# Graph layer kernel: messages scattered as float32 rows and summed with one float32 matmul per tile

## The chip, the cores and the metric

One core of a Trainium2 chip runs the kernel. The metric is the device time in microseconds (us) of one execution. The kernel before took 9566.17 us, the median of 3 runs (9565.15 to 9567.92). The profiled execution took 9570.72 us; its trace spans 9568.9 us.

## The reference

12500 nodes have 32 float32 features. 412500 edges (200000 drawn, the same reversed, and 12500 loops) come sorted by destination. Two message passing layers follow each other:

```python
diff = u[col] - u[row]                                  # row = src, col = dst
weighted_diff = weights[:, None] * diff
laplacian = jax.ops.segment_sum(weighted_diff, row, num_segments=u.shape[0])
...
h = jnp.maximum(_layernorm(x), 0.0);  x = x + _L0_gnn_ref(h, edge_weight, edge_index)
h = jnp.maximum(_layernorm(x), 0.0);  x = x + _L1_gnn_ref(h, ...)   # MLP, tensor product, segment_sum over dst
```

Layer 0 needs, for each source node, the sum of `weight * h[dst]` over its edges, and the sum of the weights. Edges are sorted by destination, so gathering `h[dst]` is local and summing by source is not.

## The kernel before

The program runs in stages with a barrier between them: "prepare", "layer0", "fold", "layer1", "result".

**Prepare** (lines 210 to 446) counts how many edges have their source in each block ("bin") of 128 nodes, and gives each bin a run of chunks of 512 rows (`SLOTS`) in the table `binned` in device memory. It also computes the normalised features `h1`. A row of `binned` (`PW` elements) holds one message. Rows that no edge fills must be zero: line 247 clears the last chunk of every bin with eight indirect DMAs, each of 128 rows of 64 slots (`HALF_ROWS`), from the tile `zeros`; line 585 clears the chunks that no bin uses, 11200 KB.

**Layer 0** (lines 500 to 692) runs over 202 groups of 2048 edges, each in four quarters of 4 tiles of 128 edges: 808 quarters. PE picks the rows `h[dst]` out of a window of 128 nodes with a one-hot matmul (three bf16 parts, line 572) and ranks the edges within their bins (lines 534 to 544). DVE multiplies by the weights (line 668) and works out each row's slot (line 670). The message is then split in three bf16 parts: ScalarE copies the first (609), DVE subtracts it (672), ScalarE copies the second (611), DVE subtracts again and writes the third (674). GpSimd (POOL) scatters 128 rows per indirect DMA, 4 per quarter, 3232 in all (line 687). It waits for the semaphores `where_ready` and `msg_ready`; the row buffer `load_b` has a slot for each of 8 quarters, and DVE waits on `sent[c]` before it writes one again. PE and ScalarE also run the edges' MLP here, for layer 1 (lines 560, 563, 597, 601).

**Fold** (lines 707 to 760) reads `binned` back in 114 groups of 8 chunks of 512 rows (line 716, two buffers) and adds each chunk into its bin's columns of `lap_ps` in PSUM. For each chunk DVE makes four one-hot tiles `low_oh0` from the node number in a row's last element (line 755, a ring of four chunks), and PE multiplies each with the rows, once for each of the three parts: 12 matmuls of 33 columns (line 738). Where in `lap_ps` they go is a register that PE's sequencer loads from the table `chunk_off` in front of each chunk (line 734). PE signals DVE with `low_read` after a chunk. After each 8 chunks PE waits for its own last matmul (line 742) and frees the buffer.

**Layer 1** gathers rows of `h2`, applies the tensor product and sums by destination. The change doesn't touch it.

Each engine runs its instructions in the order written; semaphores order the engines.

Of the kernel before, what the change touches and what calls it, by code (L numbers as in the profile page):

```python
# [5 lines left out]
P = 128  # L6
F = 32
MUL = 8
FW = F + 1
PARTS = 3  # L10
# [3 lines left out]
CT = 4  # L14
CH = TILES // CT
BC = 2 * CH
PW = PARTS * FW + 1
# [30 lines left out]
def gnn_program(nc, x, src_row, dst_row, src_col, dst_col, w_col, sh_col, radial,  # L48
# [27 lines left out]
    binned = table("binned", ((NCH + P) * SLOTS, PW), bf16)  # L76
# [6 lines left out]
    with whole:  # L83
# [25 lines left out]
        zeros = sb(whole, "zeros", [P, HALF_ROWS * PW // 2])  # L109
# [49 lines left out]
        with prep:  # L159
# [74 lines left out]
            def _(pool):  # L234
# [11 lines left out]
                for k in range(SLOTS // HALF_ROWS):  # L246
                    pool.indirect_dma_start(
                        binned.rearrange("(r q) f -> r (q f)", q=HALF_ROWS),
                        bass.IndirectOffsetOnAxis(ap=clear_i[:, k:k + 1], axis=0),
                        zeros[:].bitcast(bf16), None).then_inc(sent[k], 16)  # L250
# [208 lines left out]
        msg_made, part_made, left_made, link0 = sem("msg_made"), sem("part_made"), sem("left_made"), sem("link0")  # L459
# [5 lines left out]
        with lay0:  # L465
# [21 lines left out]
            msg = sb(lay0, "msg", [P, CT, FW])  # L487
            left = sb(lay0, "left", [P, CT, FW])
            load_b = sb(lay0, "load_b", [P, BC, CT, PW], bf16)
# [89 lines left out]
            def _(act):  # L579
                act.sem_inc(silu_done, 2)  # L580

                for s in range(2):
# [3 lines left out]
                              zeros[0:UNUSED, :].bitcast(bf16).unsqueeze(1).to_broadcast(  # L586
# [3 lines left out]
                with act.Fori(0, R) as r, act.Fori(0, G2) as g2:  # L590
                    i = r * G2 + g2
                    for c in range(BC):
# [14 lines left out]

                        act.wait_ge(msg_made, i * BC + c + 1)
                        nc.scalar.activation(load_b[:, c, :, 0:FW], msg[:], ACT.Copy).then_inc(part_made, 1)  # L609
                        act.wait_ge(left_made, i * BC + c + 1)  # L610
                        nc.scalar.activation(load_b[:, c, :, FW:2 * FW], left[:], ACT.Copy).then_inc(part_made, 1)
# [7 lines left out]
            def _(dve):  # L619
# [6 lines left out]
                with dve.Fori(0, R) as r, dve.Fori(0, G2) as g2:  # L626
# [9 lines left out]
                    for c in range(BC):  # L636
                        s, q = divmod(c, CH)
                        tiles = slice(q * CT, (q + 1) * CT)
                        if q == 0:
# [21 lines left out]
                        nc.vector.tensor_copy(load_b[:, c, :, PW - 1:PW], low_i[:, tiles].unsqueeze(2))  # L661
# [6 lines left out]
                        nc.vector.tensor_tensor(msg[:], picks, w_sb[:, s, tiles].unsqueeze(2).to_broadcast([P, CT, FW]),  # L668
                                                ALU.mult).then_inc(msg_made, 1)
                        nc.vector.tensor_tensor(where[:, c, :], slot[:], spare[:, tiles], ALU.add).then_inc(where_ready, 1)  # L670
                        dve.wait_ge(part_made, i * (2 * BC) + 2 * c + 1)
                        nc.vector.tensor_tensor(left[:], msg[:], load_b[:, c, :, 0:FW], ALU.subtract).then_inc(left_made, 1)
                        dve.wait_ge(part_made, i * (2 * BC) + 2 * c + 2)
# [465 lines left out]
```

## Time and profile before

| what | value |
|---|---|
| median of 3 runs | 9566.17 us |
| profiled execution | 9570.72 us |
| span of its trace | 9568.9 us |
| prepare and wait for data | 0 to 213.6 us |
| layer 0 | 213.6 to 4381.3 us |
| fold | 4398.05 to 5401.88 us |
| layer 1, from its first gather on | 5490.2 to 9568.9 us |

PE is TensorE's matmul, PEld its weight load, DVE is VectorE, ACT ScalarE, POOL GpSimd, SP SyncE. A float32 matmul stands in the trace as two loads and two matmuls. PEclk is the granted clock of TensorE as a share of 2.4 GHz: 0.50 is its level of 1.2 GHz. "Idle before" is the time for which an engine did nothing ahead of an instruction, with what ended it; "issue" means that no waiting is seen. Loads of registers, branches and semaphores aren't counted as busy. In a timeline like instructions in a row are merged: x12 are twelve.

### The profile page before, as it was taken

What the parts mean: (1) busy time and instruction counts of PE and PEld (TensorE: products, weight loads), DVE (VectorE), ACT (ScalarE), POOL (GpSimd) and SP (SyncE); (2) the same over time, 40 slices, a digit from 0 to 9 for tenths busy, and PEclk for the clock granted to TensorE, in tenths of its full rate; (3) what the DMA queues carried; (4) which work ended last, traced back from release to release, by engine and by line L of the source; (5) the groups of instructions that cost most, each with busy time, mean ns of one, the idle gap of its engine ahead of it and who ended that gap; (6) DMA issues with size and microseconds to landing.
All of it is one profiled execution on the core that took longest, in us unless ns stands there. A gap on an engine that the chain in (4) does not pass through costs nothing. (4 is left out here: it accounts for less than half of the span.)

```text
span 9568.9 us, 166386 instructions
## 1 busy us (share of the span) xinstructions
PE 7216.7 (75%) x42965; PEld 4626.6 (48%) x42966; DVE 6905.4 (72%) x21845; ACT 3445.2 (36%) x9819; POOL 6263.4 (65%) x6486
## 2 busy tenths in 40 slices
PE   2777877887877787784444388888888888888888
PEld 1333333333333333332333266666666666666666
DVE  5777777777777777775666577777777777777777
ACT  1222222222222222220000055555555555555555
POOL 1777777777777777772000077777777777777776
PEclk6666666666666666665555588888888888888888
DMA  4111111111111111112333422222222222222222
GB/s 154 52 50 52 52 50 52 52 50 53 52 50 52 52 50 53 52 50 75 92 92 93 81 48 42 42 44 44 44 44 44 44 44 44 44 43 42 43 44 47
DMA packets 733790, 528.31 MB, mean 55 GB/s; under 512 B 454380, under 2 KB 674801, under 8 KB 731041
## 3 DMA queue, kind: packets, MB, share of 16 engines
q1 hardware_dynamic: 493808, 259.71, 12.2%
q0 software_dynamic: 208000, 149.21, 7.6%
q10 hardware_dynamic: 31964, 119.18, 3.2%
q8 instruction: 8, 0.13, 0.0%
q14 instruction: 10, 0.08, 0.0%
HBM read 301.71 MB, written 227.90 MB: 55 GB/s over the span
## 5 line engine op out<-in xcount | busy, mean ns | idle before, releaser
L880 POOL DMA_INDIRECT hs<-h_tab,idx_sb x3232 | 3070.9, 950 | 2093.6 <-DMA base_sb<-base_f 1109.8
L687 POOL DMA_INDIRECT binned<-load_b,where x3232 | 3174.9, 982 | 1079.7 <-issue 945.5
L957 PE MATMUL paths_ps<-w_sb,hid_sb 65*128 65x256 f32 x6472 | 1773.9, 422 | 596.1 <-DVE parts L1078 594.0
L967 PE MATMUL acc_ps<-parts,onehot 128*128 128x248 f32 x6464 | 1792.9, 430 | 71.6 <-DVE parts L1078 71.6
L957 PEld LDWEIGHTS paths_ps<-w_sb,hid_sb 65*128 65x128 f32 x6472 | 1301.4, 208 | 1002.3 <-DVE parts L1078 817.3
L967 PEld LDWEIGHTS acc_ps<-parts,onehot 128*128 128x128 f32 x6464 | 1438.6, 223 | 319.4 <-DVE parts L1078 99.2
L910 ACT ACTIVATE scaled<-hs,sh_sb 128x32 f32<-128x32 f32 x3232 | 773.6, 310 | 1803.5 <-DMA hs<-h_tab,idx_sb 1790.2
L1061 DVE TENSOR_TENSOR prod<-paths_ps,scaled 128x256 f32<-128x256 f32 x2424 | 877.7, 418 | 322.6 <-ACT scaled L910 322.5
L917 ACT ACTIVATE dist<-iota_row,delta 128x128 f32<-128x128 f32 x3232 | 1020.1, 386 | 2.3 <-DVE delta L1042 2.3
L534 PEld LDWEIGHTS rank_ps<-in_bin,ones_b 128*128 128x128 bf16 x2424 | 254.7, 124 | 1561.5 <-DVE in_bin L651 1361.6
L534 PE MATMUL rank_ps<-in_bin,ones_b 128*128 128x294 bf16 (+2 forms) x2424 | 521.6, 348 | 562.4 <-DVE in_bin L651 562.4
L755 DVE TENSOR_SCALAR low_oh<-iota_b,feed 128x128 bf16<-128x128 bf16 x3648 | 676.0, 250 | 330.5 <-PE lap_ps L738 325.4
L738 PE MATMUL lap_ps<-feed,low_oh 128*128 128x33 bf16 x10944 | 473.8, 193 | 579.0 <-issue 377.1
L609 ACT ACTIVATE load_b<-msg 128x132 bf16<-128x132 f32 x808 | 257.5, 319 | 1805.5 <-DVE msg L668 1805.5
L563 PE MATMUL mlp_ps<-hid,w_bd 128*128 128x512 f32 x808 | 725.4, 995 | 0.0
L738 PEld LDWEIGHTS lap_ps<-feed,low_oh 128*128 128x128 bf16 x10944 | 378.9, 107 | 674.2 <-issue 674.2
L542 PE MATMUL rank_ps<-in_bin,ones_b 128*128 128x98 bf16 (+2 forms) x2424 | 495.3, 334 | 258.9 <-DVE slot_at L663 258.2
L663 DVE TENSOR_TENSOR slot_at<-rank_ps,in_bin 128x392 f32<-128x392 f32 x808 | 456.5, 565 | 300.1 <-PE rank_ps L537 288.5
L1048 DVE TENSOR_TENSOR vsh<-hs,sh_sb 128x96 f32<-128x96 f32 x808 | 211.8, 262 | 636.2 <-DMA hs<-h_tab,idx_sb 630.2
L655 DVE TENSOR_SCALAR pick<-rows_ps,node_col 128x512 bf16<-128x512 f32 x808 | 600.3, 743 | 0.0
L560 PE MATMUL mlp_ps<-rad_sb,w_bd 16*128 16x512 f32 x808 | 592.4, 823 | 0.0
L1071 DVE TENSOR_TENSOR parts<-paths_ps,scaled 128x512 f32<-128x512 f32 x808 | 548.6, 679 | 0.2 <-PE acc_ps L967 0.2
(178 smaller groups left out, 8805.8 us busy)
## 6 DMA issues: line engine op xcount, KB each, us to landing
hid_sb<-hidden SPq DMA_DIRECT2D x406, 256.0 KB
hidden<-hid ACTq DMA_DIRECT2D x202, 512.0 KB, 2.7
feed<-binned SPq DMA_DIRECT2D x114, 800.0 KB, 4.5
binned<-load_b,where POOLq DMA_INDIRECT x3232
hs<-h_tab,idx_sb POOLq DMA_INDIRECT x3232, 2.4
rad_sb<-in_radial_dram SPq DMA_DIRECT2D x202, 64.0 KB
binned<-zeros ACTq DMA_DIRECT2D x1, 11200.0 KB, 37.6
sh_sb<-in_sh_col_dram SPq DMA_DIRECT2D x203, 32.0 KB
```

Source lines behind the costliest of these rows:

```text
L534: nc.tensor.matmul(ranks[:, t + 1:CT, :], ones_b[:], in_bin[:, c % 2, t:t + 1, :].to_broadcast([P, CT - 1 - t, RM]), start=False, stop=Fal ...
L563: last = nc.tensor.matmul(mlp_ps[:, h, :], w2_bd[:], hid1[:, h, :], start=True, stop=True)
L655: nc.vector.tensor_scalar(pick[:, c % 2, :, :].rearrange("p t e -> p (t e)"), rows_ps[:, c % 2, :], node_col[:], None, ALU.is_equal).then_ ...
L687: pool.indirect_dma_start(binned, bass.IndirectOffsetOnAxis(ap=where[:, c, t:t + 1], axis=0), load_b[:, c, t, :], None).then_inc(sent[c], 16)
L738: last = nc.tensor.matmul(lap_ps[:, bass.ds(off, FW)], low_oh0[:, n % 4, t, :], feed[:, b, k, t, a * FW:(a + 1) * FW], start=False, stop=F ...
L755: last = nc.vector.tensor_scalar(low_oh0[:, n % 4, t, :], iota_b[:], feed[:, b, k, t, PW - 1:PW], None, ALU.is_equal)
L880: pool.indirect_dma_start(hs[:, s, t, :], None, h2_tab, bass.IndirectOffsetOnAxis(ap=idx_sb[:, s, t:t + 1], axis=0)).then_inc(got[c], 16)
L910: last = nc.scalar.activation(scaled[:, c % 2, t, MUL:MUL + F], hs[:, s, q * CT + t, :], ACT.Copy, scale=sh_sb[:, s, q * CT + t, 0:1])
L917: last = nc.scalar.activation(dist[:, t, :], iota_row[:], ACT.Square, bias=delta[:, s, q * CT + t:q * CT + t + 1])
L957: last = nc.tensor.matmul(paths_ps[:, c % 2, t, :], hid_sb[:, s, e:e + P], w3_sb[:], start=True, stop=True)
L967: last = nc.tensor.matmul(acc_ps[:, s, 0:RC], onehot[:, c % 2, t, :], parts[:, c % 2, t, :], start=(q == 0 and t == 0), stop=(q == CH - 1 ...
L1061: nc.vector.tensor_tensor(prod10[:, :, k, :].rearrange("p t (u w) -> p t u w", w=MUL), W[:, :, 3 * m2:4 * m2].rearrange("p t (u w) -> p t ...
```

## The change

A row of `binned` becomes 34 float32 numbers, 136 bytes, instead of 100 bf16 numbers, 200 bytes. The three-way split goes. The one-hot tiles of the fold and the comparison that makes them become float32, and one float32 matmul takes the place of three bf16 ones. The tile of zeros holds 64 rows of the new kind.

```diff
-PW = PARTS * FW + 1
+PW = FW + 1
...
-    binned = table("binned", ((NCH + P) * SLOTS, PW), bf16)
+    binned = table("binned", ((NCH + P) * SLOTS, PW))
...
-        zeros = sb(whole, "zeros", [P, HALF_ROWS * PW // 2])
+        zeros = sb(whole, "zeros", [P, HALF_ROWS * PW])
...
-            msg = sb(lay0, "msg", [P, CT, FW])
-            left = sb(lay0, "left", [P, CT, FW])
-            load_b = sb(lay0, "load_b", [P, BC, CT, PW], bf16)
+            load_f = sb(lay0, "load_f", [P, BC, CT, PW])
...
-                        act.wait_ge(msg_made, i * BC + c + 1)
-                        nc.scalar.activation(load_b[:, c, :, 0:FW], msg[:], ACT.Copy).then_inc(part_made, 1)
-                        act.wait_ge(left_made, i * BC + c + 1)
-                        nc.scalar.activation(load_b[:, c, :, FW:2 * FW], left[:], ACT.Copy).then_inc(part_made, 1)
...
-                        nc.vector.tensor_copy(load_b[:, c, :, PW - 1:PW], low_i[:, tiles].unsqueeze(2))
+                        nc.vector.tensor_copy(load_f[:, c, :, PW - 1:PW], low_i[:, tiles].unsqueeze(2))
...
-                        nc.vector.tensor_tensor(msg[:], picks, w_sb[:, s, tiles].unsqueeze(2).to_broadcast([P, CT, FW]),
-                                                ALU.mult).then_inc(msg_made, 1)
+                        nc.vector.tensor_tensor(load_f[:, c, :, 0:FW], picks, w_sb[:, s, tiles].unsqueeze(2).to_broadcast([P, CT, FW]),
+                                                ALU.mult).then_inc(msg_ready, 1)
                         nc.vector.tensor_tensor(where[:, c, :], slot[:], spare[:, tiles], ALU.add).then_inc(where_ready, 1)
-                        dve.wait_ge(part_made, i * (2 * BC) + 2 * c + 1)
-                        nc.vector.tensor_tensor(left[:], msg[:], load_b[:, c, :, 0:FW], ALU.subtract).then_inc(left_made, 1)
-                        dve.wait_ge(part_made, i * (2 * BC) + 2 * c + 2)
-                        nc.vector.tensor_tensor(load_b[:, c, :, 2 * FW:3 * FW], left[:], load_b[:, c, :, FW:2 * FW],
-                                                ALU.subtract).then_inc(msg_ready, 1)
...
-            feed = sb(fold, "feed", [P, RING, FEED, SK, PW], bf16)
-            low_oh0 = sb(fold, "low_oh0", [P, 4, SK, P], bf16)
+            feed = sb(fold, "feed", [P, RING, FEED, SK, PW])
+            low_oh0 = sb(fold, "low_oh0", [P, 4, SK, P])
...
                             for t in range(SK):
-                                for a in range(PARTS):
-                                    last = nc.tensor.matmul(lap_ps[:, bass.ds(off, FW)], low_oh0[:, n % 4, t, :],
-                                                            feed[:, b, k, t, a * FW:(a + 1) * FW],
-                                                            start=False, stop=False, skip_group_check=True)
+                                last = nc.tensor.matmul(lap_ps[:, bass.ds(off, FW)], low_oh0[:, n % 4, t, :],
+                                                        feed[:, b, k, t, 0:FW],
+                                                        start=False, stop=False, skip_group_check=True)
...
-                                last = nc.vector.tensor_scalar(low_oh0[:, n % 4, t, :], iota_b[:], feed[:, b, k, t, PW - 1:PW],
+                                last = nc.vector.tensor_scalar(low_oh0[:, n % 4, t, :], iota_row[:], feed[:, b, k, t, PW - 1:PW],
                                                                None, ALU.is_equal)
```

What stands in a row on PE in the fold, from the load of one chunk's offset to that of the next, before:

```order
L734 TENSOR_LOAD chunk_off
L734 ISA x2
L735 REGISTER_ALU
L738 ISA [waits low_ready]
L738 MATMUL lap_ps<-feed,low_oh 128x33 x12
L734 ISA
L734 TENSOR_LOAD chunk_off
```

and after the change (its line numbers are lower by 12):

```order
L722 TENSOR_LOAD chunk_off
L722 ISA x2
L723 REGISTER_ALU
L725 ISA [waits low_ready]
L725 MATMUL lap_ps<-feed,low_oh 128x33 x4
L722 ISA
L722 TENSOR_LOAD chunk_off
```

The wait and the work on registers are the same; 12 matmuls are now 4, and they are float32.

On DVE, the end of a quarter group of layer 0 and the start of the next, before:

```order
L663 TENSOR_TENSOR slot_at<-rank_ps,in_bin 128x392 [waits ranked]
L665 TENSOR_REDUCE slot<-slot_at 128x4 [waits rank_read]
L634 REGISTER_ALU
L668 TENSOR_TENSOR msg<-pick_ps,w_sb 128x132 [waits picked,link0]
L670 TENSOR_TENSOR where<-slot,spare 128x4
L672 TENSOR_TENSOR left<-msg,load_b 128x132 [waits part_made]
L674 TENSOR_TENSOR load_b<-left,load_b 128x4x33 [waits part_made]
L651 TENSOR_TENSOR in_bin<-iota,bin_no 128x392
```

and after:

```order
L656 TENSOR_TENSOR slot_at<-rank_ps,in_bin 128x392 [waits ranked]
L658 TENSOR_REDUCE slot<-slot_at 128x4 [waits rank_read]
L627 REGISTER_ALU
L661 TENSOR_TENSOR load_f<-pick_ps,w_sb 128x4x33 [waits picked,link0]
L663 TENSOR_TENSOR where<-slot,spare 128x4
L644 TENSOR_TENSOR in_bin<-iota,bin_no 128x392
```

The two subtractions and their two waits for ScalarE are gone; the multiply itself writes the row.

## Rows read from the trace of the kernel before

**Rows 1.** Stages: stretch, its us, busy us (xinstructions) by engine, clock, DMA.

```profile
213.60:4381.30 4167.70, 3301.90 (x18584) 1468.53 (x18584) 3017.25 (x8888) 1185.32 (x2524) 3174.91 (x3232) 0.63 0.18 51
4398.05:5401.88 1003.83, 473.78 (x10944) 378.87 (x10944) 675.15 (x3644) 0.00 (x0) 0.00 (x0) 0.50 0.32 92
5490.20:9568.90 4078.70, 3399.97 (x12959) 2744.47 (x12958) 3071.22 (x9097) 2227.55 (x7274) 3070.91 (x3232) 0.88 0.24 44
```

**Rows 2.** Line 687, scatters: ns min/median/max; waits before: us, times.

```profile
L687 POOL DMA_INDIRECT binned<-load_b,where x3232: 954/958/1362, 220.6 to 4380.4; - x191
  issue: 945.5, 3099
  DVE load_b L674: 101.5, 26
```

**Rows 3.** Timeline, layer 0's start: start us, us, engine, line, [idle <-releaser].

```profile
218.10 0.29 DVE L668 TENSOR_TENSOR msg<-pick_ps,w_sb 128x132 f32<-128x132 f32 x1
...
219.46 0.30 DVE L674 TENSOR_TENSOR load_b<-left,load_b 128x132 bf16<-128x132 f32 x1 [0.38 <-ACT load_b L611]
...
220.58 0.96 POOL L687 DMA_INDIRECT binned<-load_b,where  x1 [93.85 <-DVE load_b L674]
```

**Rows 4.** Line 247, the clearing scatters: duration ns min/median/max.

```profile
L247 POOL DMA_INDIRECT binned<-zeros,clear_i x8: 950/953/4032, 112.1 to 125.8; - x8
```

**Rows 5.** Timeline of the fold, PE and PEld: one chunk per row.

```profile
4794.81 0.52 PE L738 MATMUL lap_ps<-feed,low_oh 128*128 128x33 bf16 x12 [1.13 <-DVE low_oh L755]
...
4800.75 0.52 PE L738 MATMUL lap_ps<-feed,low_oh 128*128 128x33 bf16 x12 [0.47 <-issue]
...
4803.85 0.52 PE L738 MATMUL lap_ps<-feed,low_oh 128*128 128x33 bf16 x12 [1.56 <-DVE low_oh L755]
...
4800.74 0.41 PEld L738 LDWEIGHTS lap_ps<-feed,low_oh 128*128 128x128 bf16 x12 [0.57 <-issue]
```

**Rows 6.** Line 734, the offset's load on PE's sequencer, 4799.8 to 4800.4 us.

```profile
L734 PEldq TENSOR_LOAD <-chunk_off x1: 299/299/299, 4799.9 to 4799.9; - x1
```

**Rows 7.** Timeline of the fold, DVE: first 32 comparisons; one chunk later.

```profile
4397.18 5.30 DVE L755 TENSOR_SCALAR low_oh<-iota_b,feed 128x128 bf16<-128x128 bf16 x32 [5.11 <-DMA feed<-binned]
...
4800.32 0.74 DVE L755 TENSOR_SCALAR low_oh<-iota_b,feed 128x128 bf16<-128x128 bf16 x4 [0.28 <-PE lap_ps L738]
```

**Rows 8.** Timeline of line 528: three float32 loads, all eight, the matmuls.

```profile
178.92 0.71 PEld L528 LDWEIGHTS rank_ps<-base_slot,ident 128*128 128x128 f32 x3 [40.33 <-issue]
...
178.92 1.78 PEld L528 LDWEIGHTS rank_ps<-base_slot,ident 128*128 128x128 f32 x8 [40.33 <-issue]
...
178.95 2.00 PE L528 MATMUL rank_ps<-base_slot,ident 128*128 128x98 f32 x8 [40.28 <-PEq L159]
```

**Rows 9.** Timeline of line 312, a float32 matmul of one column.

```profile
107.42 0.58 PE L312 MATMUL count_ps<-counts,upper 128*128 128x1 f32 x2 [1.34 <-DVE chunks_w L382]
```

**Rows 10.** Timeline of preparing, DVE: float32 comparisons of 128x128.

```profile
6.63 0.28 DVE L332 TENSOR_SCALAR ident<-iota_row,iota_col 128x128 f32<-128x128 f32 x1
6.83 0.28 DVE L333 TENSOR_SCALAR strict_f<-iota_row,iota_col 128x128 f32<-128x128 f32 x1
```

**Rows 11.** Before layer 0: stretches; DVE's wait; second clear's KB, us to landing.

```profile
112.00:144.00 32.00, 2.73 (x6) 0.99 (x4) 31.37 (x30) 11.95 (x5) 12.54 (x8) 0.50 0.91 371
144.00:178.90 34.90, 0.00 (x0) 0.00 (x0) 0.01 (x1) 0.00 (x0) 0.00 (x0) 0.50 0.43 160
...
DVE node_col L642 <- DMA win_sb<-h_tab: 34.2, 1, 34.2
...
binned<-zeros ACTq DMA_DIRECT2D x1, 11200.0 KB, 37.6
```

**Rows 12.** A stretch of layer 1's start, dense float32 matmuls.

```profile
5474.00:5496.00 22.00, 17.58 (x73) 14.84 (x71) 3.99 (x6) 3.80 (x7) 4.57 (x5) 0.50 0.39 105
```

**Rows 13.** Timeline, line 563: two float32 loads, fast clock, slow clock.

```profile
4201.51 0.30 PEld L563 LDWEIGHTS mlp_ps<-hid,w_bd 128*128 128x128 f32 x2 [0.33 <-issue]
...
4216.48 0.50 PEld L563 LDWEIGHTS mlp_ps<-hid,w_bd 128*128 128x128 f32 x2 [0.44 <-issue]
```

More of the change, by code:

```diff
@@ L249, in _ @@
                         bass.IndirectOffsetOnAxis(ap=clear_i[:, k:k + 1], axis=0),
-                        zeros[:].bitcast(bf16), None).then_inc(sent[k], 16)
+                        zeros[:], None).then_inc(sent[k], 16)
                 for k in range(SLOTS // HALF_ROWS):
@@ L458, in gnn_program @@
         stored = [sem("stored0"), sem("stored1")]
-        msg_made, part_made, left_made, link0 = sem("msg_made"), sem("part_made"), sem("left_made"), sem("link0")
+        link0 = sem("link0")
         unused_clear = sem("unused_clear")
@@ L585, in _ @@
                 act.dma_start(binned[bass.ds(used * SLOTS, UNUSED * SLOTS), :].rearrange("(p k q) f -> p k (q f)", p=UNUSED, q=HALF_ROWS),
-                              zeros[0:UNUSED, :].bitcast(bf16).unsqueeze(1).to_broadcast(
+                              zeros[0:UNUSED, :].unsqueeze(1).to_broadcast(
                                   [UNUSED, SLOTS // HALF_ROWS, HALF_ROWS * PW])).then_inc(unused_clear, 16)
@@ L688, in _ @@
                                 binned, bass.IndirectOffsetOnAxis(ap=where[:, c, t:t + 1], axis=0),
-                                load_b[:, c, t, :], None).then_inc(sent[c], 16)
+                                load_f[:, c, t, :], None).then_inc(sent[c], 16)
                 for c in range(BC):
```

## The prediction

> **What bounds the kernel now.** I read the busy time by stage first, then who is waited for inside each stage, then the one stage that the change rebuilds, instruction by instruction.
>
> The stages are: preparing and a wait for data (to 213.6 us), then [rows 1] layer 0 (4167.7 us), the fold of the binned rows (1003.8 us) and layer 1 (4078.7 us). The change touches all but the last.
>
> In layer 0, PE has 3302 us of work, DVE 3017 and POOL 3175, so busy time alone doesn't say which engine bounds it. The rows of POOL do [rows 2]: its 3232 scatters take 0.958 us each (median), and in front of 3099 of them stand 945.5 us that wait for nobody, 0.305 us each, the time from one scatter to the next. Only 101.5 us wait for DVE's last part, and 93.8 of those are the wait for the first message. 3175 of work and some 985 of issue are the 4160 us from the first scatter to the last. Layer 0 is bound by how fast POOL issues scatters.
>
> In the fold, per 8 chunks of 512 rows, PE and DVE hand one-hot tiles to each other. 12 matmuls of one chunk take 0.52 us, then PE stands idle for about 0.47 us, and the next chunk starts 0.99 us after the last [rows 5]. DVE waits for PE in front of each chunk's four comparisons (0.28 us) and is four chunks ahead [rows 7]. So PE's side sets the pace, but not its array: the idle time is put down to issue. In the window that begins just after a chunk's first matmul, PE's sequencer already loads the next chunk's column offset, 299 ns from 4799.9 us [rows 6], while the array works: the chunk before the one at 4800.75 began 0.99 us earlier, at 4799.76, and its 12 matmuls end at 4800.28. The sequencer runs ahead of the array, and its own loop (load the offset, work out addresses, wait, issue) is the 0.99 us; the array's work lies hidden under it. After every 8 chunks PE waits for its own last matmul before it frees the buffer; there the idle time is 1.13 us, or 1.56 at the loop's end [rows 5]. A group of 8 is 1003.83/114 = 8.81 us [rows 1].
>
> **The change, part by part.**
>
> *Layer 0.* Per quarter group (808 of them) go two ScalarE copies and two DVE subtractions; the message is written by one DVE multiply. The chain from the multiply at 218.10 us to the end of the last part at 219.76 [rows 3] is on the path only once, before the first scatter: about -1 us. Everywhere else POOL doesn't wait for it. Scatters stay 3232, of 136 bytes a row instead of 200. Does POOL issue them faster? The clearing scatters write 12800 bytes a row and take 0.953 us (median) against 0.958 for 200 bytes [rows 2, 4], so I take no gain; the bounds are -79 us (3175 us less 3232 x 0.958, all of POOL's stretched scatters gone because DVE does less) and +32 us (0.01 us on each, twice the difference between those two row sizes). DVE and ScalarE get slack that nobody needs.
>
> *Clears before layer 0.* A row of zeros falls from 200 to 136 bytes. The eight clearing scatters move 8 x 128 x 12800 = 13.1 MB, now 8.9: 4.2 MB fewer at the 371 GB/s of that stretch is 11 us [rows 11]. From 144 to 178.9 us all engines stand; but their DMA share is only 0.43 there, and part of that wait is the node table's write, which doesn't get shorter. The second clear is 11200 KB and lands in 37.6 us; DVE waits 34.2 us for a window that is behind it [rows 11]. 7616 KB at the same rate are 12 us fewer. I take -10 and -11; the bounds are 0 and -25 together.
>
> *The fold, DVE.* The comparisons turn from bf16 to float32. Float32 comparisons of the same shape start 0.20 us apart [rows 10], those of bf16 5.30/32 = 0.166 [rows 7]. Four are 0.80 us instead of 0.66, with the 0.28 us from PE's release 1.08. What hides them is PE's 1.71 us a chunk, worked out next: I count nothing. If that cover is gone (PE stays at 0.99), they cost up to 0.09 us a chunk, 80 us.
>
> *The fold, PE.* Of 12 bf16 matmuls per chunk 4 float32 ones are left, which the trace records as two weight loads and two matmuls each: 8 pairs. The nearest rows are the four float32 matmuls L528 ahead of layer 0 (128x128 weights, 98 columns): 3 loads take 0.71 us and 8 take 1.78, so (1.78-0.71)/5 = 0.214 us from load to load [rows 8]. Is that the load or the 98 columns? L312 has one column, and its two pairs still take 0.58 us [rows 9]; and the 8 pairs with 98 columns end at 180.95, 2.03 us after the first load began, only 0.32 more than 8 x 0.214. So the load is the limit and 33 columns hide under it. Of bf16 loads 12 take 0.41 us [rows 5], 0.034 each: the kernel trades 12 x 0.034 for 8 x 0.214 = 1.71 us. That is more than the sequencer's 0.99, so the array becomes the bound, and the sequencer's loop is hidden under it. A group of 8 chunks is 64 x 0.214 + 0.21 (the tail: a third of the way from 0.58 - 2 x 0.214 = 0.15 for one column to 0.32 for 98) = 13.91 us, and then the same idle time of (1.13+1.56)/2 = 1.345 us, since PE still waits for its own last matmul there. 114 x 13.91 + 113 x 1.345 = 1738 us, against 1003.8: **+734 us**. The feed's DMAs get smaller (544 KB instead of 800) and have longer; they hide.
>
> Here a rule of the Trainium skill bears on the price. "TensorE: Matmul & The Clock Gate", section "LDWEIGHTS (loading the stationary operand)", gives a load's time by its columns alone, their number over 1.2 GHz. By it, as an estimate, a load of 128 columns is 0.107 us, 8 are 0.86, under the sequencer's 0.99. The row of this case shows 0.214 us, twice that; the rule is the second rival below, with a small chance.
>
> *Sum.* 734 - 10 - 11 - 1 = +712 us on the profiled execution. That one took 9570.7 us (span 9568.9), the median of the runs is 9566.2, 4.5 lower: 9566.2 + 712 = **10278 us**.
>
> **Rivals.**
>
> 1. *The clock rises.* The whole fold runs at a granted clock of 0.50, the 1.2 GHz level [rows 1]. If the array, now loaded all the time, gets 2.4 GHz, two loads take 0.30 us instead of 0.50 [rows 13], the pace halves to about 0.107, 8 pairs are 0.86 us, and the sequencer's 0.99 us is the bound again. Only the last chunk of each group is longer: 0.86 + 0.2 instead of 0.52, +0.54 x 114 = 61 us. 61 - 22 = +39: 9605 us (up to 80 more if DVE's comparisons then bind). For it: layer 1, with PE busy for 3400 of 4079 us, has 0.88. Against it: between 5474 and 5496 us PE is busy 17.6 of 22 us with float32 matmuls, its weight loads 14.8, and the clock stays at 0.50 [rows 12]. That stretch, 128x125 weights and at most 128 columns, is the nearest to the new fold. The same page of the Trainium skill, "TensorE: Matmul & The Clock Gate", section "Part 1: The HAM clock gate", says that the slow clock is the default and that activity releases it. By that rule this trace agrees in layer 1 and doesn't in those 22 us. Chance 0.06.
>
> 2. *The load is cheap when few columns stream (other side).* Place: the fold's weight loads. If the 0.214 us came from the pair and not from the load, the array would stay under the sequencer's 0.99 us. The point is 0.99/8 = 0.124 us per pair; under it the fold costs nothing but tails, and at the bf16 price of 0.034 a group is as long as before. Then only the 22 us of the other terms remain: 9544 us, faster. At 0.107 a pair it would be rival 1's 9605. L312 speaks against it: one column, same pace. Chance 0.04 for both.
>
> 3. *The sequencer doesn't run ahead.* If the offset's load waits for a longer queue, idle time of 0.47 us comes on top of each chunk's 1.71 + 0.21: 2.39 x 912 + 114 x (1.345 - 0.47) = 2280 us, +1276 - 22: 10820 us. The offset's load that starts under the array's work [rows 6] speaks against it, but it shows a queue of 0.4 us, not 1.7. Chance 0.05.
>
> That the change doesn't do what it says (still 12 matmuls) is excluded by the order of PE's instructions, in which 4 stand per chunk.
>
> **How the numbers follow.** Forecast 0.84, rivals 0.06, 0.04 and 0.05, other 0.01. The forecast's own bounds: layer 0 -79 to +32, clears from -4 more to +21 (nothing gained), the tail and idle time of a group 0.3 us less to 0.6 more (-34 to +68, since the last matmul's release may take longer), the pair 0.213 to 0.216 (-7 to +15). They won't all fall on one side: 10190 to 10390 us. That leaves out some 0.15 for the rivals, so it stands as the range. Under 0.2% (19 us) two versions of this kernel can't be told apart. Faster: rival 2 at its cheap end, 0.03. Same: 0.01. Slower: 0.96.
>
> **What would show it.** Layer 0: scatters still about 0.958 us with 0.30 between them, from some 20 us earlier on. Fold: PE idle inside a group gone, weight loads 8 per chunk at 0.214 us and busy nearly all the time, DVE waiting 0.9 us per chunk for PE, clock 0.50, length about 1738 us. Layer 1 unchanged at 4079. The forecast is wrong if the fold's clock is near 1, if a chunk is under 1.2 us or over 2.2, or if POOL's time from scatter to scatter moves from 1.263 us.

## The result: 7.4% slower, and where the time went

| | median | range | runs |
|---|---|---|---|
| before | 9565.66 us | 9564.75 to 9567.92 | 4 |
| after | 10265.22 us | 10261.62 to 10290.79 | 4 |

The ratio is 1.074, with a 95% interval of 1.0727 to 1.0752. The profiled execution of after took 10290.79 us (span 10289.0), the longest of its four. Medians differ by 699.6 us, spans by 720.1 us.

The stages of after, as [rows 1] has them of before (with preparing as its first row; columns as there):

```profile
0.00:198.73 198.73, 35.01 (x451) 28.12 (x453) 104.49 (x197) 25.03 (x12) 16.69 (x23) 0.68 0.40 141
198.73:4369.25 4170.52, 3278.75 (x18560) 1479.45 (x18558) 2533.06 (x7256) 682.91 (x907) 3186.23 (x3232) 0.64 0.17 45
4385.28:6115.97 1730.69, 1579.84 (x7296) 1564.94 (x7296) 795.64 (x3644) 0.00 (x0) 0.00 (x0) 0.50 0.13 36
6205.78:10288.95 4083.17, 3401.80 (x12953) 2744.69 (x12952) 3069.91 (x9097) 2227.65 (x7274) 3075.60 (x3232) 0.88 0.23 44
```

The second row is from the first scatter to the end of the last. The scatters begin 21.9 us earlier (198.73 instead of 220.58 [rows 3]). The fold is 1730.7 us instead of 1003.8, +726.9, and is nearly the whole result. In it PE's weight loads are busy for 1565 of 1731 us, where it was 379 of 1004. The granted clock is 0.50 through it, as before.

Timeline of after's fold, PE, PEld and DVE, the rows that answer to [rows 5] and [rows 7]:

```profile
4810.73 13.86 PE L725 MATMUL lap_ps<-feed,low_oh 128*128 128x33 f32 x64 [1.51 <-DVE low_oh L742]
4825.75 13.86 PE L725 MATMUL lap_ps<-feed,low_oh 128*128 128x33 f32 x64 [1.16 <-DVE low_oh L742]
...
4810.73 13.73 PEld L725 LDWEIGHTS lap_ps<-feed,low_oh 128*128 128x128 f32 x64 [1.64 <-issue]
...
4800.73 0.87 DVE L742 TENSOR_SCALAR low_oh<-iota_row,feed 128x128 f32<-128x128 f32 x4 [0.83 <-PE lap_ps L725]
```

Before, one row of PE was one chunk with 0.47 us of idle time ahead. Now one row is a whole group of 8 chunks: no idle time is left inside, and 64 loads in 13.73 us are 0.2145 each. The sequencer's loop is hidden, DVE waits 0.83 us per chunk, and the only gaps are the two kinds that stood at the groups' ends before. The trace names DVE as releaser of those gaps because a chunk's first matmul waits for it; but DVE works four chunks ahead and had made the tiles of the chunk at 4810.73 over 5 us earlier.

Layer 0 of after, its scatters and who waits (us, times), answering to [rows 2], and the second clear and the wait behind it, answering to [rows 11]:

```profile
L675 POOL DMA_INDIRECT binned<-load_f,where x3232: 955/962/1362, 198.7 to 4368.3; - x191
...
  issue: 982.2, 3224
  DVE where L663: 72.1, 8
...
  DVE load_f L654: 1296.8, 734
...
binned<-zeros ACTq DMA_DIRECT2D x1, 7616.0 KB, 26.5
...
DVE node_col L635 <- DMA win_sb<-h_tab: 25.7, 1, 25.7
```

POOL still issues without a pause. The slack went to DVE, which now waits 1297 us in front of line 654 until scatters have landed and their buffer is free.

### The profile page after: what moved, and what is told of

It is laid out like the page before. It is cut to its first block and busy times, and to the rows that moved or that the text cites. A ratio compares the mean times of both kernels' runs of the same rounds, so it can differ in the third digit from the quotient of the medians.

```text
span 10289.0 us, 155858 instructions
## 1 busy us (share of the span) xinstructions
PE 8309.8 (81%) x39317; PEld 5829.6 (57%) x39318; DVE 6544.4 (64%) x20229; ACT 2943.6 (29%) x8203; POOL 6278.5 (61%) x6486
## 5 line engine op out<-in xcount | busy, mean ns | idle before, releaser
L675 POOL DMA_INDIRECT binned<-load_f,where x3232 | 3186.2, 986 | 1054.3 <-issue 982.2
L725 PE MATMUL lap_ps<-feed,low_oh 128*128 128x33 f32 x7296 | 1579.8, 402 | 203.4 <-DVE low_oh L742 203.4
L725 PEld LDWEIGHTS lap_ps<-feed,low_oh 128*128 128x128 f32 x7296 | 1564.9, 332 | 218.8 <-issue 218.8
L742 DVE TENSOR_SCALAR low_oh<-iota_row,feed 128x128 f32<-128x128 f32 x3648 | 796.6, 282 | 933.4 <-PE lap_ps L725 929.1
L654 DVE CAST load_f<-low_i 128x4 f32<-128x4 int32 x808 | 155.5, 192 | 1310.6 <-DMA binned<-load_f,where 1296.8
L532 PEld LDWEIGHTS rank_ps<-in_bin,ones_b 128*128 128x128 bf16 x2424 | 271.1, 126 | 1152.9 <-issue 671.2
L595 ACT ACTIVATE hid<-mlp_ps,b_col 128x512 f32<-128x512 f32 x404 | 277.6, 687 | 1772.3 <-PE mlp_ps L558 1772.1
L599 ACT ACTIVATE hid<-mlp_ps,b_col 128x512 f32<-128x512 f32 x404 | 277.7, 687 | 1600.6 <-PE mlp_ps L561 1600.6
L558 PE MATMUL mlp_ps<-rad_sb,w_bd 16*128 16x512 f32 x808 | 682.3, 940 | 0.0
L540 PEld LDWEIGHTS rank_ps<-in_bin,ones_b 128*128 128x128 bf16 x2424 | 157.8, 114 | 801.9 <-DVE slot_at L656 801.5
```

Source lines behind the costliest of these rows:

```text
L540: nc.tensor.matmul(ranks[:, 0:t, :], ones_b[:], in_bin[:, c % 2, t:t + 1, :].to_broadcast([P, t, RM]), start=False, stop=False, skip_group ...
L558: last = nc.tensor.matmul(mlp_ps[:, h, :], w1_bd[:], rad_sb[:, s, h * 512:(h + 1) * 512], start=True, stop=True)
L675: pool.indirect_dma_start(binned, bass.IndirectOffsetOnAxis(ap=where[:, c, t:t + 1], axis=0), load_f[:, c, t, :], None).then_inc(sent[c], 16)
L725: last = nc.tensor.matmul(lap_ps[:, bass.ds(off, FW)], low_oh0[:, n % 4, t, :], feed[:, b, k, t, 0:FW], start=False, stop=False, skip_grou ...
L742: last = nc.vector.tensor_scalar(low_oh0[:, n % 4, t, :], iota_row[:], feed[:, b, k, t, PW - 1:PW], None, ALU.is_equal)
```

## The experiments

All are timed against runs of the kernel before on the same chip. There were three chips: `a_one_col`, `a_half_load`, `a_fixed` and `a_wide` ran on the first (the kernel before had a median of 9580.1 us there), `b_multi`, `s_split`, `f_zero2` and `f_zero3` on the second (9570.9), `a_rows200` and the three with `_nock` in their names on the third (9571.5). The edits below are shortened: names in front of `matmul`, waits and lines that only follow from those shown are left out.

### 1. Does the weight load set the pace, or the columns that stream?

`a_one_col` streams one column:

```diff
-  matmul(lap_ps[:, bass.ds(off, FW)], low_oh0[:, n % 4, t, :], feed[:, b, k, t, 0:FW], ...)
+  matmul(lap_ps[:, bass.ds(off, 1)],  low_oh0[:, n % 4, t, :], feed[:, b, k, t, 0:1], ...)
```

> The changed kernel, with one moving column instead of 33 in every matmul of the fold (32 of 33 message columns are not summed). Theory, the weight load sets the pace: load to load stays 0.21 us, only the tail of a group of 8 chunks gets shorter (0.15 instead of 0.21 us), 7 us in all: fold about 1724 us, whole about 10258 us. Rival, the streaming of columns sets the pace: with one column a chunk falls under the 0.99 us of the sequencer's loop, fold about 1065 us, whole about 9600 us. The granted clock stays 0.50 either way.

Measured 10285.8 us, ratio 1.0733 (1.0715 to 1.0751). Its fold, and a group:

```profile
4387.41:6112.42 1725.01, 1574.13 (x7296) 1564.93 (x7296) 795.58 (x3644) 0.00 (x0) 0.00 (x0) 0.50 0.13 36
...
4826.45 13.81 PE L725 MATMUL lap_ps<-feed,low_oh 128*128 128x1 f32 x64 [1.15 <-DVE low_oh L742]
```

32 of 33 columns gone take 5.7 us off the fold's 1730.7. They cost nothing but the tail: 13.81 us per group instead of 13.86.

`a_half_load` keeps the 33 columns and loads half of the one-hot tile:

```diff
-  matmul(lap_ps[:, bass.ds(off, FW)],    low_oh0[:, n % 4, t, :],    ...)
+  matmul(lap_ps[0:64, bass.ds(off, FW)], low_oh0[:, n % 4, t, 0:64], ...)
```

> The changed kernel, with 64 of the 128 one-hot columns as weights in the fold (the other 64 rows of every window are not summed). Theory, a float32 load costs by its columns: 0.107 us each, 8 are 0.86 us, less than the sequencer's loop of 0.99 us, so the fold is 1003.8 us and some 61 us of tails, 1065 us, whole about 9600 us, with idle time in front of each chunk again. Rival, the load costs a fixed 0.213 us whatever its columns: fold stays 1731 us, whole 10265 us.

Measured 9594.4 us, ratio 1.0015 (1.0005 to 1.0024). Its fold, and a group of PE and of PEld:

```profile
4386.13:5422.25 1036.12, 885.10 (x7296) 843.43 (x7296) 794.22 (x3644) 0.00 (x0) 0.00 (x0) 0.50 0.22 60
...
4823.22 7.81 PE L725 MATMUL lap_ps<-feed,low_oh 128*64 128x33 f32 x64 [1.54 <-DVE low_oh L742]
...
4823.22 7.68 PEld L725 LDWEIGHTS lap_ps<-feed,low_oh 128*64 128x64 f32 x64 [1.67 <-issue]
```

With half the columns in each load nearly all of the extra 727 us is gone: 32 are left. The price goes by the columns loaded. A group is 7.81 us, 0.976 per chunk. 8 x 0.107 would be 0.86, so something else holds it back again. Shorter stretches of the timeline part the chunks; the loads of two chunks, and the four comparisons that DVE makes beside the second:

```profile
4824.16 0.93 PEld L725 LDWEIGHTS lap_ps<-feed,low_oh 128*64 128x64 f32 x8
4825.15 0.93 PEld L725 LDWEIGHTS lap_ps<-feed,low_oh 128*64 128x64 f32 x8
...
4825.26 0.87 DVE L742 TENSOR_SCALAR low_oh<-iota_row,feed 128x128 f32<-128x128 f32 x4
```

Here the next chunk begins 0.99 us after the last, the pace of [rows 5], and DVE's four comparisons fill only 0.87 us of that. So DVE isn't what holds the chunks back; the sequencer's loop is what is left, and `f_zero3` below shows it at work once more. My 61 us of tails on top of 1003.8 were too many.

### 2. Is the sequencer hidden?

`a_fixed` takes the offset's load away (all chunks are added into one place):

```diff
-  off = pe.value_load(chunk_off[0:1, bass.ds(j * (RING * FEED) + n, 1)], ...)
+  off = 0
```

> The changed kernel, with a constant column offset in the fold, so PE's sequencer loads none (all chunks are added into the same 33 columns). Theory, the sequencer's loop is hidden under the loads inside a group and stands open only at a group's end, where PE waits for its own last matmul: 64 pairs stay 13.86 us, the idle time of 1.10 to 1.55 us after each group gets 0.3 us (the load alone) to 0.8 us (its address work too) shorter: fold 34 to 90 us shorter, whole 10175 to 10231 us. Rival 3 of the prediction in weak form (the sequencer holds back every chunk): more than 0.3 us per chunk gone, over 270 us.

Measured 10190.7 us, ratio 1.0635 (1.0617 to 1.0653), 95 us under `a_one_col` on the same chip. Two rows of PE:

```profile
4827.32 13.86 PE L725 MATMUL lap_ps<-feed,low_oh 128*128 128x33 f32 x64 [0.28 <-PE lap_ps L725]
4841.87 3.40 PE L725 MATMUL lap_ps<-feed,low_oh 128*128 128x33 f32 x15 [0.70 <-PE lap_ps L725]
```

The group is 13.86 us, to the hundredth what it was with 8 offset loads in it, so the loop is hidden inside a group, as [rows 6] had suggested from a queue of only 0.4 us. At the end of a group it isn't: the gaps of 1.16 and 1.51 us fall to 0.28 and 0.70, and the fold to 1633.7 us, 97 less. One pass of the offset's load with its checks and address work costs 0.8 to 0.9 us when nothing covers it, a little more than the upper end of what I expected.

### 3. What would raise the clock?

The fold has TensorE busy for 91% of the time at a granted clock of 0.50. `a_wide` is `a_fixed` with 128 moving columns:

```diff
-  matmul(lap_ps[:, 0:FW], low_oh0[:, n % 4, t, :], feed[:, b, k, t, 0:FW], ...)
+  matmul(lap_ps[:, 0:P],  low_oh0[:, n % 4, t, :], feed[:, b, k].rearrange("p s f -> p (s f)")[:, 0:P], ...)
```

> As a_fixed, but with 128 moving columns instead of 33 in every matmul of the fold (128 columns of neighbouring rows are summed into one place). Theory A, activity of the loads counts for the clock as much as that of the matmuls: the clock stays 0.50, the pace 0.21 us (as with 98 columns before layer 0), only the tail is 0.2 us longer per group: some 25 us more than a_fixed. Theory B, the clock follows the streaming of columns and not the loads, of which the fold has enough and yet 0.50: with four times the columns the granted clock rises towards 1.00, the pace halves to about 0.107 us, a chunk takes 0.86 us, fold 780 us shorter than in a_fixed.

Measured 9453.8 us, ratio 0.9866 (0.985 to 0.9882): 737 us less than `a_fixed`, for nearly four times the columns. Its whole fold, the fold's first stretches, and a group:

```profile
4380.58:5279.99 899.41, 846.07 (x7296) 824.92 (x7296) 795.59 (x3644) 0.00 (x0) 0.00 (x0) 1.00 0.26 69
...
4380.58:4384.00 3.42, 3.41 (x16) 3.42 (x17) 3.08 (x16) 0.00 (x0) 0.00 (x0) 0.50 0.01 4
4384.00:4388.00 4.00, 4.00 (x37) 4.00 (x37) 3.54 (x17) 0.00 (x0) 0.00 (x0) 0.98 0.00 0
...
4823.62 7.41 PE L724 MATMUL lap_ps<-feed,low_oh 128*128 128x128 f32 x64 [0.65 <-DVE low_oh L741]
...
4823.61 7.22 PEld L724 LDWEIGHTS lap_ps<-feed,low_oh 128*128 128x128 f32 x64 [0.84 <-DVE low_oh L741]
```

The fold's first 3.4 us have 0.50, the next 4 us 0.98, and the whole fold 1.00, the 2.4 GHz level. A load of 128 columns then takes 7.22/64 = 0.113 us instead of 0.2145. Theory A falls. The two folds are busy with the same 7296 loads and matmuls, and differ in the columns that stream.

Does that work with the right result? `f_zero2` and `f_zero3` are the changed kernel with one or two blocks of 33 zero columns behind the message's; they add zero to the neighbouring windows. `f_zero3`:

```diff
-BLK = 15
+BLK = 13
+WIDE = 3
-  feed = sb(fold, "feed", [P, RING, FEED, SK, PW])
+  feed_all = sb(fold, "feed_all", [P, WIDE, RING * FEED * SK * PW])
+  feed = feed_all[:, 0, :].rearrange("p (b k s f) -> p b k s f", b=RING, k=FEED, s=SK)
-  matmul(lap_ps[:, bass.ds(off, FW)], low_oh0[:, n % 4, t, :], feed[:, b, k, t, 0:FW], ...)
+  at = (n * SK + t) * PW
+  matmul(lap_ps[:, bass.ds(off, WIDE * FW)], low_oh0[:, n % 4, t, :], feed_all[:, :, at:at + FW], ...)
+  nc.vector.memset(feed_all[:, 1:WIDE, :], 0.0)
```

With 13 windows in each PSUM bank it takes eight banks instead of seven; the bound of the offset table moves with them.

> The changed kernel, with 66 moving columns in each matmul of the fold: 33 of the message, 33 of zeros behind it, which add zero to the next window (14 windows per bank instead of 15). Same result as the changed kernel. Theory B (clock follows the columns streamed, load time hides them), with 33 columns at 0.50 and 128 at 1.00 known: 66 columns lie between; if the clock rises, the pace is 0.107 us and the fold about 1040 us, since the offset loads are still there (whole about 9590 us); if not, the fold stays near 1731 us (whole 10265 us). I put the rise at 0.5. Theory A (the constant offset, not the columns, raised it): no rise.

> The same with 99 moving columns, 66 of them zeros (13 windows per bank, 8 banks). Theory B: the clock rises to 1.00 as with 128 columns, the pace falls to 0.107 us and the fold to 1020 to 1060 us, where the sequencer's loop or DVE's float32 comparisons (0.226 us each with 128 columns streamed) set the pace: whole 9570 to 9610 us, level with the kernel before. Theory A (no rise without a constant offset): 1731 us, 10265 us.

`f_zero2` took 10274.8 us, ratio 1.0731 (1.0713 to 1.0749), `f_zero3` 9632.4 us, ratio 1.0061 (1.0045 to 1.0078). First the fold of `f_zero2`:

```profile
4369.71:6106.95 1737.24, 1586.40 (x7296) 1564.96 (x7296) 795.36 (x3644) 0.00 (x0) 0.00 (x0) 0.50 0.13 36
```

Then the fold of `f_zero3`, one of its groups, and stretches around the start of the group before it:

```profile
4371.12:5468.06 1096.94, 945.91 (x7296) 924.51 (x7296) 795.62 (x3644) 0.00 (x0) 0.00 (x0) 0.93 0.21 57
...
4825.19 7.77 PE L728 MATMUL lap_ps<-feed_all,low_oh 128*128 128x99 f32 x64 [1.16 <-DVE low_oh L746]
...
4813.00:4814.90 1.90, 0.43 (x4) 0.26 (x3) 1.27 (x7) 0.00 (x0) 0.00 (x0) 1.00 0.06 5
4814.98:4816.50 1.52, 1.52 (x11) 1.52 (x12) 0.36 (x2) 0.00 (x0) 0.00 (x0) 0.87 0.88 244
4816.50:4819.00 2.50, 2.50 (x14) 2.50 (x13) 1.39 (x7) 0.00 (x0) 0.00 (x0) 0.50 0.22 68
...
4820.00:4824.00 4.00, 4.00 (x37) 3.87 (x35) 3.85 (x19) 0.00 (x0) 0.00 (x0) 1.00 0.00 0
```

66 columns leave the clock at 0.50 and the fold within 7 us of 1730.7; 99 give 0.93. Theory A, that the constant offset had raised the clock in `a_wide`, is excluded: the offsets are loaded here. A group at a clock of 1.00 is 7.77 us, 0.971 per chunk, more than 8 x 0.113 = 0.90: the sequencer's loop again. 114 such groups with gaps of 1.335 us would be 1037 us, within my 1020 to 1060, but the fold is 1097. The stretches show where the other 60 us are: behind the gap at a group's end (PE busy for 0.43 of 1.90 us) the clock falls to 0.50 for some 3 us and comes back. Two thirds of the columns here are zeros, and they still pay: `f_zero3` takes 642 us less than `f_zero2` on the same chip.

### 4. How much of the change is the float32 matmul?

`s_split` keeps the float32 rows, the layer 0 and the clears of the change, and splits them into bf16 parts in the fold, where ScalarE and GpSimd had nothing to do. Its one-hot tiles and their comparisons are bf16 again, and three groups of rows are buffered instead of two:

```diff
-RING = 2
+RING = 3
-  low_oh0 = sb(fold, "low_oh0", [P, 4, SK, P])
+  low_oh0 = sb(fold, "low_oh0", [P, 4, SK, P], bf16)
+  nc.scalar.activation(part[:, b, :, 0, :], feed[:, b, :, 0:FW], ACT.Copy)
+  nc.gpsimd.tensor_tensor(left[:, b], feed[:, b, :, 0:FW], part[:, b, :, 0, :], ALU.subtract)
+  nc.scalar.activation(part[:, b, :, 1, :], left[:, b], ACT.Copy)
+  nc.gpsimd.tensor_tensor(part[:, b, :, 2, :], left[:, b], part[:, b, :, 1, :], ALU.subtract)
-  one float32 matmul per tile, moving feed[:, b, k, t, 0:FW]
+  three bf16 matmuls per tile, moving part[:, b, k * SK + t, a, :]
```

> One part of the change alone: rows of 136 bytes in float32 in layer 0 and the clears as changed, but the fold splits them into three bf16 parts itself (ScalarE copies and GpSimd subtractions on whole groups of 8 chunks, feed ring of 3) and runs the 12 bf16 matmuls per chunk as before. Theory, all of the +727 us is the float32 matmul: fold back at 1000 to 1015 us; the rest keeps the -12 and -9 us of the clears and the few us more in layer 0 and 1: whole 9550 to 9565 us. Rival, the splitting chain of some 6 us per group of 8.8 us, or its traffic, becomes the bound: fold over 1100 us.

Measured 9575.0 us, ratio 1.0005 (0.9995 to 1.0014). Layer 0's scatters, the fold, and one moment in it:

```profile
199.97:4346.69 4146.72, 3268.04 (x18560) 1474.81 (x18558) 2530.46 (x7256) 682.76 (x907) 3161.34 (x3232) 0.64 0.17 45
4369.52:5399.72 1030.20, 475.41 (x10944) 380.71 (x10944) 1023.49 (x3632) 250.81 (x225) 485.37 (x226) 0.50 0.22 60
...
4384.30 2.15 POOL L751 TENSOR_TENSOR left<-feed,part 128x1056 f32<-128x1056 f32 x1 [4.89 <-ACT part L742]
...
4384.35 2.15 DVE L765 TENSOR_SCALAR low_oh<-iota_b,feed 128x128 bf16<-128x128 bf16 x1 [0.18 <-PE lap_ps L730]
...
L765 DVE TENSOR_SCALAR low_oh<-iota_b,feed x3648: 235/241/2243, 4361.8 to 5396.2; 128x128 bf16<-128x128 bf16 x192
```

Without the float32 matmul and its float32 tiles, 700 of the 727 us are gone; the expectation was right in that. That the matmul's loads took them and not DVE's float32 comparisons is shown by sections 1 and 2 and by DVE's wait of 0.83 us per chunk in after. The fold is still 15 us longer than I put it and 26 longer than before's, more than the 21 us that the clears gained. The last two timeline rows and the row of all comparisons (shortest, median and longest in ns) show the reason: a comparison that takes 0.24 us by itself lasts 2.15 us, just as long as GpSimd's subtraction that began 0.05 us ahead of it. DVE was busy for 675 us in before's fold and is for 1023 of 1030 here. This trace agrees with what the Trainium skill says in "SBUF — State Buffer", section "Who interferes with whom": the two engines share a pair of ports, and where both need it, whoever issues first holds it for its whole instruction. ScalarE and GpSimd were free, but DVE's time was not free to take.

`a_rows200` puts the bytes back, 16 unused columns in each row, which are set to zero once ahead of layer 0:

```diff
-PW = FW + 1
+PW = FW + 17
...
+  nc.vector.memset(load_f[:], 0.0)
```

> The changed kernel, with 16 unused float32 columns (zeros) in each binned row, so that rows are 200 bytes and the clears write 12800 bytes a row, as before the change; the rest is the changed kernel. Theory, the start of layer 0 is 22 us earlier because the clears write fewer bytes, and POOL's scatters cost the same at 136 and 200 bytes: first scatter back at about 220 us, scatters within 5 us of those of s_split_nock on this chip, fold within 10 us of 1731 (a feed of 800 KB hides), whole about 1.0755 of the kernel before, some 10285 us. Rival, row bytes cost POOL time: the scatters' stretch is more than 15 us longer.

Measured 10279.3 us, ratio 1.0738 (1.072 to 1.0756). Its first scatter, its stretch of scatters, its fold and its second clear:

```profile
219.27 0.96 POOL L676 DMA_INDIRECT binned<-load_f,where  x1 [92.47 <-DVE where L664]
...
219.27:4366.06 4146.79, 3249.99 (x18560) 1467.30 (x18558) 2529.14 (x7256) 682.79 (x907) 3161.68 (x3232) 0.64 0.18 52
4382.94:6113.64 1730.70, 1579.83 (x7296) 1564.92 (x7296) 795.30 (x3644) 0.00 (x0) 0.00 (x0) 0.50 0.18 53
...
binned<-zeros ACTq DMA_DIRECT2D x1, 11200.0 KB, 37.5
```

On the same chip the two kernels below with 136-byte rows, `s_split_nock` and `f_zero3_nock`, begin their scatters at 198.2 and 200.2 us, so the bytes are 19 to 21 us of the earlier start. The scatters take as long at 200 bytes as at 136 (4146.8 against 4145.5 and 4147.9 us), and so does the fold. What differs on that chip is `b_multi_nock`, which has before's layer 0: 4162.3 us, and GpSimd busy for 3176.7 of them instead of 3160.2 to 3162.7. So on this chip layer 0 is shorter by 14 to 17 us, and not by its bytes. Only one kernel with before's layer 0 stands against the three, and on the first chip kernels with one and the same layer 0 differ by as much as 8 us (4165.2 in `a_wide`, 4173.3 in `a_one_col`). With DVE busy for 3009 us in one and 2529 in the others, less stretching of scatters by DVE is a possible reason, which no run isolates.

### 5. Where the fold before had time to give

`b_multi` is the kernel before, with one load for the eight offsets of a group; `b_multi_nock` also leaves out the run-time check of their bounds:

```diff
+  _, offs = nc.values_load_multi_w_load_instructions(
+      chunk_off[0:1, bass.ds(j * (RING * FEED) + b * FEED, FEED)], engines=[mybir.EngineType.PE],
+      min_val=0, max_val=6 * 512 + BLK * FW - FW,
+      skip_runtime_bounds_check_because="chunk_off is clamped to this range when it is written")  # b_multi_nock
   for k in range(FEED):
-      off = pe.value_load(chunk_off[0:1, bass.ds(j * (RING * FEED) + n, 1)], ...)
+      off = offs[k]
```

> The kernel before (bf16 parts), with PE's eight column offsets of a group loaded by one instruction instead of one per chunk. Theory, the sequencer's loop of 0.99 us per chunk sets the pace of the fold before, and the offset's load with its address work is 0.3 us or more of it: a chunk falls to between 0.66 us (DVE's four bf16 comparisons, 4 x 0.166) and 0.75 us, fold 1003.8 us down to 720 to 800 us, whole about 9290 to 9370 us. Rival, the matmuls' own issue or DVE's handover is the 0.99 us: the fold stays within 30 us of 1003.8.

> As b_multi, and the run-time bounds check of the eight offsets left out (the table is clamped when it is written), which takes 16 sequencer instructions per group away. Theory, the 3.4 to 3.8 us of idle PE at each group's start in b_multi are mostly those checks: they fall to 1.0 to 1.8 us, then DVE's four bf16 comparisons per chunk (0.65 us) set the pace, a group is 5.5 to 6.8 us instead of 7.5, fold 630 to 780 us, whole 9200 to 9350 us. Rival, the load of eight values itself takes that time: fold stays near 856 us, whole near 9420 us.

`b_multi` took 9422.3 us, ratio 0.9842 (0.9826 to 0.9859), 52 us over the range I gave, with a fold of 856 us where I had 720 to 800; `b_multi_nock` 9196.4 us, ratio 0.9606 (0.959 to 0.9622). Groups of `b_multi`:

```profile
4805.16 3.90 PE L741 MATMUL lap_ps<-feed,low_oh 128*128 128x33 bf16 x96 [3.82 <-issue]
4812.47 3.90 PE L741 MATMUL lap_ps<-feed,low_oh 128*128 128x33 bf16 x96 [3.42 <-issue]
```

The fold and groups of `b_multi_nock`, and its DVE:

```profile
4401.54:5028.54 627.00, 419.85 (x10944) 358.06 (x10944) 601.35 (x3644) 0.00 (x0) 0.00 (x0) 0.50 0.51 147
...
4804.24 4.19 PE L742 MATMUL lap_ps<-feed,low_oh 128*128 128x33 bf16 x96 [1.12 <-DVE low_oh L759]
4809.93 4.14 PE L742 MATMUL lap_ps<-feed,low_oh 128*128 128x33 bf16 x96 [1.50 <-DVE low_oh L759]
...
4799.78 7.99 DVE L759 TENSOR_SCALAR low_oh<-iota_b,feed 128x128 bf16<-128x128 bf16 x48
```

The reading of [rows 5] was right: 0.47 us of idle PE in each chunk was the sequencer's. In `b_multi` it is in one piece of 3.4 to 3.9 us per group, which falls to 1.1 to 1.5 when the checks are left out. Now DVE works nearly without a pause, 601 of 627 us, and is the bound. The fold is 377 us shorter than before's: 148 by the one load, 229 by the missing checks. Leaving out the checks alone, with a load per chunk, wasn't run. This kernel is faster than before and after.

`s_split_nock` and `f_zero3_nock` are the two others with the same offsets.

> s_split with the offsets of b_multi_nock: float32 rows of 136 bytes, split in the fold. Theory, the chain ScalarE, GpSimd, ScalarE, GpSimd (1.1 + 2.15 + 1.1 + 2.15 us and four hand-overs, about 7 us a group), which runs one group at a time, becomes the bound: fold 800 to 860 us, whole 9340 to 9400 us. Rival, it hides as in s_split: fold within 30 us of b_multi_nock's, whole some 15 us under it.

> f_zero3 (float32 matmuls, 99 moving columns of which 66 are zeros) with the offsets of b_multi_nock. Theory, the clock stays at 1.00 and DVE's float32 comparisons set the pace (0.237 us each in f_zero3, 0.95 per chunk against 8 x 0.107 = 0.86 of the array): a group is 7.6 + 0.5 us, fold 880 to 950 us, whole 9420 to 9490 us, faster than the kernel before by 1 to 1.5% with the change's own float32 matmuls. Rival, the sequencer's hold-ups in f_zero3 kept nothing back: fold stays near 1097 us, whole near 9630 us.

`s_split_nock` took 9571.3 us, ratio 0.9999 (0.9989 to 1.0008), with a fold of 1023.2 us, 8.98 per group. Both theories missed: with DVE held for two subtractions of some 2.15 us per group, I estimate a group from the rows above as 32 x 0.166 + 2 x (2.15 - 0.24) = 9.1 us, and a faster sequencer has nothing to give. `s_split` had the same (1030.2/114 = 9.04).

`f_zero3_nock` took 9543.4 us, ratio 0.9969 (0.9957 to 0.998). Its fold, its groups of PE, the second one's weight loads, and DVE at the fold's start and inside a group:

```profile
4369.39:5383.55 1014.16, 863.35 (x7296) 844.98 (x7296) 795.61 (x3644) 0.00 (x0) 0.00 (x0) 0.98 0.23 62
...
4824.29 7.38 PE L732 MATMUL lap_ps<-feed_all,low_oh 128*128 128x99 f32 x64 [1.12 <-DVE low_oh L750]
4833.18 2.19 PE L732 MATMUL lap_ps<-feed_all,low_oh 128*128 128x99 f32 x16 [1.51 <-DVE low_oh L750]
...
4824.28 7.22 PEld L732 LDWEIGHTS lap_ps<-feed_all,low_oh 128*128 128x128 f32 x64 [1.28 <-issue]
...
4368.38 4.01 DVE L750 TENSOR_SCALAR low_oh<-iota_row,feed_all 128x128 f32<-128x128 f32 x20 [4.41 <-DMA feed_all<-binned]
...
4816.95 7.12 DVE L750 TENSOR_SCALAR low_oh<-iota_row,feed_all 128x128 f32<-128x128 f32 x32 [1.80 <-PE lap_ps L732]
```

The change with its own float32 matmuls becomes 0.3% faster than before, not the 1 to 1.5% that I expected. A group is 7.38 us, near the 7.6 that I expected, but not for my reason: DVE isn't the bound inside it. At the fold's start, when its tiles are free, DVE makes 20 comparisons in 4.01 us, 0.20 each; inside a group 32 take 7.12, 0.22 each, because it waits for PE to release a tile. The 64 loads run without a gap in 7.22 us, 0.113 each, and set the pace. With a load of offsets per chunk a group was 7.77 us (`f_zero3`), so the sequencer had held back 0.39 us per group. The gap at its end, for which I had put in 0.5 us, is 1.12 and 1.51: the one load of eight offsets stands as open there as the load of one did.

## Why the prediction was right, and where it was off

The forecast was 10278 us, the time 10265; the range and the sign held, and so did the mechanism that it named, the fold's float32 weight loads. By its steps:

- **The fold, PE (+734): +726.9.** The mechanism and its price hold. A load of 0.214 us from [rows 8] measured 0.2145, a group 13.86 us against 13.91, its gap 150.84/113 = 1.335 us against 1.345, with no idle time inside. The two tests of it (one column: 5.7 us less; half the load: 695 us less) show the cause. The 7 us too many are the tail, 0.05 x 114 = 6, and the gap, 1.
- **The fold, DVE (0): right,** hidden under 1.71 us. The 0.20 us of [rows 10] holds in the fold too: 20 comparisons in 4.01 us where nothing holds them back.
- **Clears (-10 and -11): -12.1 and -8.5.** The standstill that [rows 11] has from 144 to 178.9 us ends at 166.85, and DVE's wait for the window is 25.7 us instead of 34.2. Each was off by 2 to 2.5, in opposite directions. Measured -21.9 with the first message, predicted -22.
- **Layer 0 (0): its size stays open, and it is small.** In the two profiled executions it is +9.8 us, 4170.5 against 4160.7. But scatters have a median of 962 ns in after and in all four kernels of the first chip, and 958 or 959 in before and in all kernels of the other two, with either kind of row. On the third chip the new layer 0 is shorter by 14 to 17 us, on the second (`s_split`, `f_zero3`, `f_zero2` against `b_multi`: 4146.7, 4153.6, 4153.8, 4158.4) by 5 to 12. The row size did nothing, as I said; the slack of DVE, whose effect I took at nothing with a bound of -79, may have given that little. The medians moved by 12 us less than predicted. 7 of them are the fold; that layer 0 is the rest isn't shown, as before and after weren't profiled side by side.
- **Layer 1 (0): +4.5.** Kernels with the same layer 1 differ as much on one chip: 4075.3 to 4087.4 us. Nothing to explain.
- **Rival 1, the clock rises:** it didn't, in the changed kernel. Its condition, that TensorE is loaded all the time, was met and was not enough: with 13.73 of a group's 13.86 us spent in loads the clock was 0.50. With more columns streaming and no more loads it was 1.00 (`a_wide`). Its price was about right: 0.107 us a pair and a fold of 1065 us, against 0.113 and 1097 or 1014 in the `f_zero3` kernels. Beside the Trainium skill's rule that activity releases the slow clock ("TensorE: Matmul & The Clock Gate", section "Part 1: The HAM clock gate") stand these two rows: 1565 us of weight loads in a fold of 1731 with 33 columns each stayed at 0.50, and the same 7296 loads with 128 columns each had 1.00.
- **Rival 2, the load is cheap under few columns:** excluded by `a_one_col`. Of the rule of the Trainium skill, "TensorE: Matmul & The Clock Gate", section "LDWEIGHTS (loading the stationary operand)", columns over 1.2 GHz, the proportion holds: half the columns took the fold from 1731 to 1036 us, though there the sequencer's loop held it too. The size, 0.107 us for 128 columns, is half of what a float32 load measured at a granted clock of 0.50 (0.2145), and near what it measured at 1.00 (0.113).
- **Rival 3, the sequencer doesn't run ahead:** excluded by `a_fixed`, whose groups are 13.86 us as well.

## What to carry over

Where a tile is loaded as weights for one narrow matmul, count loads and not columns: float32 loads here cost 2 x 0.214 us a tile against 3 x 0.034 for three bf16 parts, and cutting 12 matmuls to 4 made PE's busy time in the fold 3.3 times as long (1579.8 us for 473.8). Before touching an engine's work in a loop, look whether the engine or its sequencer sets the pace: the 0.47 us of "issue" in each chunk led to 377 us for a few lines, more than the other row layouts tried here gave. And an engine that is idle isn't free help if it holds a neighbour: read the neighbour's longest instruction, not its own busy share.

## What the runs showed of the hardware that I had not expected

- Float32 folds with the same 7296 loads were granted 0.50 with 1, 33 and 66 columns in each matmul, 0.93 to 0.98 with 99, and 1.00 with 128. 33 more columns of zeros made a kernel 642 us faster.
- After a gap of 1.5 us the clock could fall to 0.50 for some 3 us (`f_zero3`, stretches above). It didn't after each such gap: `f_zero3_nock` has the same gaps and 0.98 instead of 0.93. What decides isn't shown.
- A comparison on DVE of 0.24 us lasted 2.15 us, the length of a GpSimd subtraction that had begun just before it.
- One load of eight offsets with checks kept PE idle for up to 3.82 us in the rows above, without them for 1.5.
